# Combination between the experts' steps: the root ahead of its step's scatter, shift, rows, product and sum two steps later

## The edit

The root of a group now stands in front of the scatter of its step in GpSimd's order. The shift moves from three to four steps behind the group's sum (it has a table of its own), the normed rows from three to five, the product with the gain from five to seven, the sum with the residual from six to seven. For a group that follows one beginning behind the last slot the distance becomes 8 steps instead of 1, so that group 15 begins at step 80 instead of 76; group 15's load and store move with it.

```diff
--- before.py
+++ after.py
@@ -1809,7 +1809,7 @@
     for g in range(GROUPS):
         soonest = REACH[g] + 5
         if at:
-            soonest = max(soonest, at[-1] + (3 if at[-1] < SLOTS else 1))
+            soonest = max(soonest, at[-1] + (3 if at[-1] < SLOTS else 8))
         at.append(soonest)
     return at
 
@@ -1819,10 +1819,11 @@
 STATS_AT = [c + 1 for c in SUM_AT]
 MEANS_AT = [c + 2 for c in SUM_AT]
 ROOT_AT = [c + 2 for c in SUM_AT]
-NORM_AT = [c + 3 for c in SUM_AT]
-GAIN_AT = [c + 5 for c in SUM_AT]
+SHIFT_AT = [c + 4 for c in SUM_AT]
+NORM_AT = [c + 5 for c in SUM_AT]
+GAIN_AT = [c + 7 for c in SUM_AT]
 XB_AT = [min(c - 1, SLOTS - 3 + g - 14) for g, c in enumerate(SUM_AT)]
-LAST_AT = [c + 6 for c in SUM_AT]
+LAST_AT = [c + 7 for c in SUM_AT]
 STORE_AT = [c + 14 for c in SUM_AT]
 END = max(STORE_AT) + 1
 
@@ -1964,11 +1965,11 @@
                 nc.gpsimd.tensor_tensor(rstd[:, m], var[:, m], power[:, :], ALU.pow).then_inc(s_rstd, 1)
 
             for s in range(END):
-                if s < SLOTS:
-                    scatter(s)
                 for g in range(GROUPS):
                     if ROOT_AT[g] == s:
                         root(g)
+                if s < SLOTS:
+                    scatter(s)
             for k in range(NB_E):
                 pool.wait_ge(s_out[k], 32 * len(range(k, SLOTS, NB_E)))
 
@@ -2107,7 +2108,7 @@
                         stats(g)
                     if MEANS_AT[g] == s:
                         means(g)
-                    if NORM_AT[g] == s:
+                    if SHIFT_AT[g] == s:
                         shifts(g)
                     if GAIN_AT[g] == s:
                         gain(g)
```

## What the kernel has to compute

```python
x = x + _L0_attn_ref(_layernorm(x), W, b, input_bias, scale)
x = x + _L0_ffn_ref(_layernorm(x), w_qkv, w_o, g1, b1, wg, w1, bb1, w2, bb2, g2, b2)

# in _L0_ffn_ref, behind attention:
h = layernorm(x + o, g1, b1)
probs = softmax(h @ wg)
topv, topi = top_k(probs, 2)
topv = topv / topv.sum(-1)
w = (topv[..., None] * one_hot(topi, 8)).sum(-2)
h1 = gelu(einsum('bsd,edf->ebsf', h, w1) + bb1)
y = einsum('ebsf,efd->ebsd', h1, w2) + bb2
moe = einsum('ebsd,bse->bsd', y, w)
return layernorm(h + moe, g2, b2)
```

## Where the time went without the edit

| | |
|---|---|
| median of 3 runs | 1079.33 us (1078.89 to 1080.09) |
| profiled execution, own time | 1081.07 us |
| span in the profile | 1079.3 us |
| busy PE / DVE / ACT / POOL | 900.2 / 806.6 / 720.2 / 599.0 us |
| mean granted TensorE clock | 0.9 of full |

### Its profile

How to read it: one execution, slowest core, us unless ns; L and a number is a source line. 1 busy time by engine, 2 the same in 40 slices (tenths; PEclk the granted TensorE clock), 3 DMA queues, 4 the chain that set the end, 5 groups by cost and what they waited for, 6 DMA issues and landing times. The chain is left out here.

```text
span 1079.3 us, 25610 instructions
## 1 busy us (share of the span) xinstructions
PE 900.2 (83%) x7463; PEld 739.8 (69%) x7463; DVE 806.6 (75%) x2271; ACT 720.2 (67%) x1759; POOL 599.0 (55%) x813
## 2 busy tenths in 40 slices
PE   2569999999999999989999898339997886868861
PEld 1457777777767767767777565229997886868861
DVE  2559889899999999999998786736664664656654
ACT  4667888889888878878866556317765554555542
POOL 8002354547766667777686657735664454445443
PEclk9559999999999999999999998659997887888776
DMA  1044435434544545454354550532342333424322
GB/s 54 30 126 107 130 94 141 102 107 111 143 117 119 130 106 142 106 142 118 109 135 121 128 141 22 142 96 82 95 137 79 104 114 96 121 81 126 105 63 58
DMA packets 137335, 115.51 MB, mean 107 GB/s; under 512 B 17632, under 2 KB 125796, under 8 KB 137200
## 3 DMA queue, kind: packets, MB, share of 16 engines
q1 hardware_dynamic: 127984, 96.42, 34.5%
q0 software_dynamic: 8640, 16.93, 4.9%
q10 hardware_dynamic: 576, 0.53, 0.2%
HBM read 61.12 MB, written 52.58 MB: 105 GB/s over the span
## 5 line engine op out<-in xcount | busy, mean ns | idle before, releaser
L603 POOL TENSOR_SCALAR_AFFINE_SELECT b_PT<-b_PT 128x256 f32<-128x256 f32 (+1 forms) x384 | 194.2, 521 | 182.5 <-ACT b_PT L800 179.2
L1123 DVE TENSOR_REDUCE b_m_neg<-b_ps_m 128x2 f32<-128x512 f32 (+1 forms) x384 | 256.2, 680 | 40.6 <-PE b_ps_m L1550 22.0
L800 ACT ACTIVATE b_PT<-b_ps_s 128x512 f32<-128x512 f32 x384 | 224.0, 598 | 56.8 <-PE b_ps_s L1526 27.5
L1955 POOL DMA_INDIRECT results<-e_Y,e_X x142 | 156.1, 1099 | 169.7 <-DVE e_Y L2043 144.1
L2146 PE MATMUL e_ps_y<-c_w,e_h 128*128 x1136 | 162.5, 304 | 54.6 <-ACT e_h L2004 54.6
L2146 PEld LDWEIGHTS e_ps_y<-c_w,e_h 128*128 128x128 f32 x1136 | 153.9, 218 | 57.6 <-issue 57.6
L2004 ACT ACTIVATE e_h<-e_ps,e_bb 128x256 f32<-128x256 f32 x284 | 113.2, 471 | 72.9 <-PE e_ps L2138 72.5
L643 POOL DMA_INDIRECT slots<-c_pay,b_pos x128 | 131.0, 1024 | 42.8 <-issue 30.9
L1550 PE MATMUL b_ps_m<-c_QK 128*128 128x256 f32 x512 | 120.7, 324 | 0.0
L1529 PE MATMUL b_ps_s<-c_QK 128*128 128x512 f32 x256 | 117.8, 470 | 1.0 <-ACT b_PT L800 0.9
L1543 PE MATMUL b_ps_m<-c_QK 128*128 128x128 f32 x512 | 97.2, 314 | 0.0
(11 more groups left out here) (230 smaller groups left out, 2131.0 us busy)
## 6 DMA issues: line engine op xcount, KB each, us to landing
c_QK<-qk_scr SPq DMA_DIRECT2D x128, 192.0 KB
qk_scr<-b_qk_hi SPq DMA_DIRECT2D x64, 256.0 KB, 2.7
e_X<-slots SPq DMA_DIRECT2D x71, 130.0 KB, 2.2
qk_scr<-b_qk_lo SPq DMA_DIRECT2D x32, 256.0 KB, 3.0
f_G<-results SPq DMA_DIRECT2D x32, 256.0 KB, 3.3
a_X<-in_L_attn_x_dram SPq DMA_DIRECT2D x16, 256.0 KB, 6.4
x<-a_X SPq DMA_DIRECT2D x16, 256.0 KB, 3.3
b_X<-x SPq DMA_DIRECT2D x32, 128.0 KB, 5.9
```

The costliest lines, as they stand in the source:

```text
L603: nc.gpsimd.affine_select(out=tri, in_=tri, compare_op=ALU.is_ge, fill=0.0, base=0, pattern=[[0, tri.shape[1]], [1, P]], channel_multiplie ...
L800: nc.scalar.activation(PT[:, g % 2, q % 3], ps_s[:, q % 2], ACT.Exp, scale=HD ** -0.5).then_inc(s_e, 1)
L1123: nc.vector.tensor_reduce(out, scores, AX.X, ALU.max, negate=True).then_inc(s_red, 1)
L1955: nc.gpsimd.indirect_dma_start(dram["results"][:, :], bass.IndirectOffsetOnAxis(X[:, j % NB_X, u, D:D + 1].bitcast(u32), 0), Y[:, n, u, :] ...
```

## Measured

The kernel now needs 7.1% less time.

The changed kernel takes 1002.37 us (median; 999.08 to 1004.8), the kernel before in the same comparison 1079.11 us. The ratio is 0.9288, with a 95% interval from 0.9259 to 0.9317: 77 us less, faster. The profiled execution took 1002.16 us, its span is 1000.4 us.

The account below looks back on a forecast made before the run. It held that the combination's waits stop TensorE in the experts' loop; 47 steps at 3.8 instead of 5.2 us save 66 us, tail unchanged, giving 1013 us, 8 in 10 between 997 and 1038; faster 0.95, same 0.02, slower 0.03.

Parts of the forecast that it names:

- That the waits go: Experts' loop from about 806 us: TensorE's 54.6, ScalarE's 66.3 and VectorE's 53.9 us of waiting would go nearly entirely.
- The path through ScalarE: Experts' loop: TensorE waits 54.6 us for gelu, ScalarE before it 66.3 us for the shift, VectorE 53.9 us for the root.
- 3.8 us a step: Experts' loop: estimated step time after the change, against 5.2 us before, since VectorE and GpSimd would then be dense.
- The sum: Experts' loop: 47 steps, each 1.4 us shorter, would save 66 us.
- undisturbed step: Experts' loop: one step without combination takes 3.43 us; the forecast expected not to get back all the way to it.
- the first stop: Experts' loop, from about 806 us: TensorE's first halt by the combination; the forecast counted savings on the 47 steps behind it.
- The tail: Behind the last expert step: taken as unchanged, group 14's statistics freed from group 13's rows, group 15's sum behind group 14's result.
- The way to the slower side: GpSimd's root, waiting for the means, delays scatters; VectorE waits for its four result buffers: 1100 us, chance of slower 0.03.

## Looking back

### Why the prediction was right, and where it was wrong

**The main cause.** The experts' loop takes one slot of rows a step, and the groups of the combination stand between its steps. Before, VectorE's shift of each group stood directly behind the weighting of a step's result, while GpSimd's root, which it needs, stood behind the scatter of that same result. Thirteen times in the loop VectorE therefore waited for scatters and root, 53.9 us together, and the loop stopped with it: TensorE stood still for 54.6 us behind gelu, and the matmuls after a stop ran at the lower clock (16 products took 3.78 us instead of 1.79). The change puts distance between root and shift. In the loop from 800 us on TensorE's idle time went from 55.0 to 5.1 us, and the same 1469 matmuls took 172.9 us instead of 202.0 us at a granted clock of 0.99 instead of 0.83. These two, 49.9 and 29.1 us, make up the 78.9 us by which the span fell (79.0 in these windows, which end at full microseconds); the median fell by 77 us, to 1002.37 us.

**That the waits go.** Right. It was argued that the shift's wait of up to 5.0 us lies within what the change gives it, and that GpSimd's scatter ahead of the root made it. In the loop of the changed kernel no wait of the shift for the root and none of TensorE for gelu is left. The Trainium skill has the rule beneath this, in "PSUM — Partial Sum Buffer", section "Engine vs sequencer instructions": the queues of ScalarE, VectorE and GpSimd are strictly first in, first out. By that rule a wait placed early in an engine's order holds all that stands behind it; the trace agrees, with a shift that lasts 0.17 us and held everything that VectorE had behind it for 4.68 us.

**Two parts, one gain.** The prediction counted the root's place and the later shift together and did not say that they overlap. With the root's place alone the kernel took 1015.29 us (63 of the 77 us), with the later steps alone 1004.05 us (75 us). By the order of the program either moves root and shift apart by one step, 3.43 us where nothing stops it, against a mean wait of 53.9/13 = 4.15 us. With the root alone 1.5 us a wait remained in the loop, and ScalarE, whose rows stood in the same step as the shift, passed them on to TensorE (20.5 us). With the later steps alone VectorE still waited for the root, 11.6 us in the loop, but TensorE only 4.3 us. On top of the later steps the root's place adds nothing that these runs can measure (ratios 0.9288 and 0.9295, with intervals that overlap). The traces suggest why: in the loop of the whole change VectorE's 11.6 us of waiting for the root are gone, but its wait for the loads of results is 13.0 us instead of 3.6. No run tried the root's place with sooner loads against the later steps with sooner loads.

**The path through ScalarE.** It was told as the path: the normed rows wait, gelu waits behind them, TensorE waits for gelu. That is what ended last in the kernel before, but there is a second path just behind it. With ScalarE's rows, the product and the sum moved later as in the change and root and shift left alone, the kernel took 1057.94 us: TensorE stopped 13 times in the loop for VectorE's low part of the next rows, 41.7 us. VectorE's own wait had to go, not only ScalarE's.

**The step that was mis-sized: 3.8 us a step.** The sum allowed 3.8 us for each of 47 steps, because the other engines, VectorE with 3.0 us and GpSimd with 3.3 us of work a step, would be too dense for the 3.43 us of an undisturbed step. Measured from the start of the products at 808.58 us to the last result at 978.1 us it was 169.5/47 = 3.61 us; before, 243.9/47 = 5.19 us. The reason was wrong as well. What is left above 3.43 us came from loads of results that land late: VectorE waited 13.0 us for them. With these loads issued one step sooner that wait fell to 0.2 us, the kernel took 994.28 us, and a step, measured in the same way, (968.7 - 806.28)/47 = 3.46 us. TensorE was busy for 167.8 of 168 us there, with VectorE at 86% and GpSimd at 82%, or 97% with the gaps in front of its scatters. So the work of the two engines was about as large as forecast (by these shares of 3.46 us, 3.0 and 3.4 us a step), but it fitted beside TensorE's: an engine that is nearly full was taken for one that slows the loop, and here it did not.

**A term left out.** The sum began behind the first stop and did not count the stop itself: the products that began at 813.00 us before began at 808.58 us after, 4.4 us. With it and with the measured steps, 4.4 + 243.9 - 169.5 = 78.8 us, which is the gain seen; the forecast had 66 us and 1013 us. Both misses lie on the same side, so the forecast was 11 us too slow, and no luck is in it by which one made up for the other.

**The tail.** The time from the last weighted result to the end was taken as unchanged, and it was: 22.4 us before and 22.3 us after. What group 15's later place (step 80 instead of 76) does alone was not tried; with the root's place alone, where it stays at 76, the tail is 23.6 us, and in the other three runs, where it is at 80, it is 23.6 to 24.4 us.

**The way to the slower side.** The slower outcome had the root, waiting for the means in front of a scatter, hold up GpSimd's scatters, and VectorE wait for its result buffers behind them. Neither wait appears in the loop of the changed kernel. But GpSimd had little to spare: it was idle for VectorE's results for 10.5 us of the 172 us from 806 to 978 us, against 108.5 us of 251 before, and 24.7 us more went into the gaps in front of scatters.

### To carry to other kernels

A value that one engine makes behind the consumer of X, and that another engine needs right behind the producer of X, waits for everything in between every time, here 4.15 us on the mean, thirteen times, for an instruction of 0.17 us: look for a short instruction with a large idle time in front of it, and see what its releaser stood behind. Here one step of distance on either side brought most of the gain (63 and 75 of 77 us), so try the two sides apart before counting both. When such stops go, the loop gets shorter, and loads that had slack in steps lose it in time, here 13.0 us of a wait that was not there before: look next for waits that are new in the list.

### What the runs showed of the hardware

Of the 79 us, 29.1 came from the clock beside 49.9 us of waits. With thirteen stops of 4.2 us on the mean (54.6 us) the granted clock of the loop was 0.83, and the products of a step took 3.78 us instead of 1.79 us behind such a stop; with thirteen stops of 1.6 us on the mean (20.5 us, the longest 3.0 us) it was 0.99. So cutting the stops by 34 us gave back the clock almost whole.

GpSimd's scatters became slower, and how dense the loop is does not order them. Changed kernel, costliest groups of the page (busy us, mean ns of one, idle time before):

```profile
L1956 POOL DMA_INDIRECT results<-e_Y,e_X x142 | 166.2, 1170 | 79.0 <-DVE e_Y L2044 47.0
```

One takes 1170 ns on the mean where it took 1099 ns before. With ScalarE's rows, the product and the sum moved alone it takes 1169 ns as well, though VectorE is busy for only 63% of the loop there, against 58% before and 82% in the changed kernel. The Trainium skill's "GPSIMD Engine Reference", section "Specifications", says that GpSimd shares its interfaces to SBUF with VectorE and contends with some of its instructions. Longer scatters could come of that, but VectorE's busy share does not go with the means here, and the cause stays open.
